# A routing step for the second quarter of the tokens, moved into and right behind the attention loop

**Trace summary.** One profiled execution on the slowest core, in us unless ns is written; L12 is line 12 of the kernel. 1 busy time (PEld: TensorE's weight loads), 2 busy tenths in 40 slices (PEclk: granted clock), 3 DMA queues, 4 the chain that ended last, 5 costly groups with the idle time before them and its releaser, 6 DMA issues.

```text
span 804.3 us, 19173 instructions
## 1 busy us (share of the span) xinstructions
PE 672.8 (84%) x5772; PEld 613.1 (76%) x5773; DVE 547.7 (68%) x1884; ACT 418.1 (52%) x1056; POOL 421.9 (52%) x452
## 2 busy tenths in 40 slices
PE   2449999999998890651599999999999999999994
PEld 1438888888887760541599999999989999999993
DVE  8827667978679589534575776767776776675553
ACT  2626666666856640331455555564665655554552
POOL 2077777777666758777214443445344434444334
PEclk9559999999999975565699999999999999999998
DMA  9991555256211312469524242332423423112111
GB/s 293 278 248 47 142 148 136 66 131 194 89 35 44 129 53 84 149 216 305 172 80 126 61 171 79 106 131 86 158 62 112 143 104 118 61 59 93 54 60 49
DMA packets 90102, 97.93 MB, mean 122 GB/s; under 512 B 10027, under 2 KB 79029, under 8 KB 89900
## 3 DMA queue, kind: packets, MB, share of 16 engines
q1 hardware_dynamic: 71548, 62.39, 25.7%
q0 software_dynamic: 18480, 34.66, 13.6%
HBM read 81.85 MB, written 31.13 MB: 140 GB/s over the span
## 4 chain that ended last, share of the span: by engine, by line
PE 75%; DVE 10%; ACT 5%; issue 4%; DMA 3%; POOL 2%; SPq 1%; POOLq 0%; DVEq 0%; ACTq 0%
PE psE L1500 16%; PE psY L1294 9%; PE psE L1502 8%; PE psH L1490 8%; PE psH L1489 8%; PE psH L1491 8%; PE psQ L1283 4%; PE psQ L1304 4%; PE codes L1257 3%; PE psT L1266 2%; PE psH L1473 2%; ACT xT L1581 1%; DVE stats L676 1%; POOL expert_in L545 1%; PE psL L1334 1%
## 5 line engine op out<-in xcount | busy, mean ns | idle before, releaser
L517 POOL DMA_INDIRECT nbr<-xn_rows,idx x160 | 163.9, 1024 | 93.8 <-issue 81.4
L1500 PE MATMUL psE<-w_parts,h_hi 128*128 128x512 f32 x552 | 202.6, 400 | 0.0
L1745 ACT ACTIVATE z_all<-psH,b1T 128x384 f32<-128x384 f32 x192 | 112.3, 585 | 163.8 <-PE psH L1491 163.8
L1197 DVE TENSOR_TENSOR h_lo<-z_all,h_hi 128x384 fp32r<-128x384 f32 x192 | 106.6, 558 | 96.2 <-ACT h_hi L1746 92.1
L1502 PE MATMUL psE<-w_parts,h_lo 128*128 128x256 f32 x552 | 154.7, 280 | 0.0
L601 POOL DMA_INDIRECT out<-y_out,tok_now x72 | 74.4, 1034 | 114.3 <-DVE y_out L1173 98.2
L1489 PE MATMUL psH<-x_hi,w_hi 128*128 128x384 f32 (+2 forms) x384 | 125.3, 326 | 3.9 <-DVE x_lo L1152 2.2
L1490 PE MATMUL psH<-x_lo,w_hi 128*128 128x384 f32 (+2 forms) x384 | 125.8, 328 | 0.0
L1491 PE MATMUL psH<-x_hi,w_lo 128*128 128x384 f32 (+2 forms) x384 | 125.2, 326 | 0.0
L1500 PEld LDWEIGHTS psE<-w_parts,h_hi 128*128 128x128 f32 x552 | 103.7, 188 | 19.1
L1746 ACT ACTIVATE h_hi<-psH,b1T 128x384 fp32r<-128x384 f32 x192 | 111.1, 579 | 0.0
(11 more groups left out here) (353 smaller groups left out, 1157.6 us busy)
## 6 DMA issues: line engine op xcount, KB each, us to landing
w_raw<-in_L_ffn_W SPq DMA_DIRECT2D x16, 1024.0 KB, 5.6
x_in<-expert_in SPq DMA_DIRECT2D x25, 390.0 KB, 3.5
adj_even<-in_adj SPq DMA_DIRECT2D x4, 2048.0 KB
late<-in_adj SPq DMA_DIRECT2D x4, 2048.0 KB
expert_in<-pad_row SPq DMA_DIRECT2D x8, 520.0 KB
x_all<-in_x SPq DMA_DIRECT2D x4, 1024.0 KB, 9.2
xn_rows<-z_all SPq DMA_DIRECT2D x4, 1024.0 KB
out<-x_all SPq DMA_DIRECT2D x4, 1024.0 KB, 6.7
```

What stands on the lines that cost most here:

```text
L517: pool.indirect_dma_start(nbr[:, u * K + k, :], None, xn_rows, bass.IndirectOffsetOnAxis(ap=idx[:, u, k:k + 1], axis=0), bounds_check=ROW0 ...
L1197: dve.tensor_tensor(h_lo[:, hc, :], h_f[:, hc, :], h_hi[:, hc, :].bitcast(F32), ALU.subtract).then_inc(hl_ready, 1)
L1500: pe.matmul(psE[:, q, :], h_hi[:, hc, m], w2_parts[:, b, hc].rearrange("p s c -> p (s c)"), start=(hc == 0), stop=False)
L1745: act.activation(h_f[:, hc, :], psH[:, hc % RING, 0:T], ACT.Relu, bias=b1T[:, e * HC + hc:e * HC + hc + 1])
```

**Old kernel.**

| what | value |
|---|---|
| time, median of 3 runs | 804.33 us (804.25 to 804.75) |
| the profiled execution's own time | 806.01 us |
| its span in the trace | 804.3 us |
| PE, DVE, ACT, POOL busy | 672.8, 547.7, 418.1, 421.9 us |
| the attention loop's last copy ends | at 275.7 us |
| the first expert matmul starts | at 391.6 us |

**Computes.**

```python
def reference(x, adj, Wq, Wk, Wv, W_router, W1, b1, W2, b2):   # x: 4096 x 256
    x = x + _L0_gnn_ref(_layernorm(x), adj, Wq, Wk, Wv)         # attention over the few neighbours in adj
    x = x + _L0_ffn_ref(_layernorm(x)[None], W_router, W1, b1, W2, b2)[0]
    return x

def _L0_gnn_ref(s, adjacency, Wq, Wk, Wv):
    q, k, v = s @ Wq.T, s @ Wk.T, s @ Wv.T
    mask = adjacency.T
    attn = softmax(where(mask, q @ k.T, -1e30), axis=1)
    return where(mask, attn, 0.0) @ v

def _L0_ffn_ref(x, W_router, W1, b1, W2, b2):                   # 8 experts, top 2
    probs = softmax(x_flat @ W_router)
    topk_p, topk_i = top_k(probs, 2)
    combine = (one_hot(topk_i, 8) * (topk_p / topk_p.sum(-1))[..., None]).sum(1)
    for e in range(8):
        out += combine[:, e:e + 1] * (relu(x_flat @ W1[e] + b1[e]) @ W2[e] + b2[e])
```

**Patch.** The second quarter's transposes, copies and logits are made in the loop's steps 25 to 31 and right behind them, in the way of the first quarter (both through one PSUM buffer, `psX1`). On VectorE the second quarter's routing stands ahead of the plan of the packed tile; the part of the plan that sets the number of rounds, and the fourth quarter's shares, go behind the one-hots. TensorE makes the second quarter's ranks ahead of the flags' ranks, and packs the extra tile in one piece. The flags of 16 tiles instead of 8 are made early, and four of the twelve sums steps move (steps 26 to 29 become 27, 29, 30, 31).

```diff
-SUMS = tuple(EARLY + n for n in (0, 1, 2, 3, 6, 7, 8, 9, 14, 15, 16, 17))
+SUMS = tuple(EARLY + n for n in (0, 1, 2, 3, 6, 7, 8, 9, 15, 17, 18, 19))
-        early_XT = [psRT[:, C:2 * C], psX1[:, 0:C]]
+        early_XT = [psX1[:, 0:C], psX1[:, 0:C]]
...
# VectorE, plan_rounds
-                planning(dve.tensor_scalar(keep[:, QT:NT], flag[:, QT:NT], -1.0, 1.0, ALU.mult, ALU.add))
-                planning(dve.tensor_scalar(hide[:, QT:NT], flag[:, QT:NT], HIDE, None, ALU.mult))
-                shares(3, 3 * QT, NT)
                 dve.wait_ge(ranked, 1)
                 planning(dve.tensor_copy(based[:], psT[:, C:C + 2]))
                 planning(dve.tensor_scalar(rank[:], ranks[:, 0], based[:, 0:1], None, ALU.add))
+
+            def plan_rest():
                 planning(dve.tensor_reduce(rounds_f[:, 0:1], psT[0:1, 0:P], AX.X, ALU.max))
...
# VectorE, behind the loop
             dve.sem_inc(routep_step[1], ROUTEP)
+            route(1)
             plan_rounds()
             one_hots(0)
+            plan_rest()
+            shares(3, 3 * QT, NT)
             deviation_of(2, 0)
-            route(1)
...
# TensorE, in and behind the loop
+                if t > SECOND:
+                    logit_of(1, t - SECOND - 1)
+                if t >= SECOND:
+                    rows_transposed(1, t - SECOND)
                 if t == CHOOSE + 1:
                     ranks_of(0)
+            logit_of(1, QT - 2)
+            rows_transposed(1, QT - 1)
             project(NT - 2, NT)
+            logit_of(1, QT - 1)
             weigh(NT - 1, GT - 1)
             project(NT - 1, NT)
...
+            ranks_of(1)
             pe.wait_ge(flagged, 1)
...
-            logits(1)
-            pack_part(0, 0, NT // 2)
-            ranks_of(1)
-            pack_part(0, NT // 2, NT)
+            pack_tile(0)
             logits(2)
...
# ScalarE, in and behind the loop
+                if t > SECOND:
+                    rows_turned(1, t - SECOND - 1)
                 step(t, t % GT)
+            act.wait_ge(x2_ready, 2 * QT + 2)
+            norm_rows(1, 1, QT - 1)
+            rows_turned(1, QT - 2)
             act.wait_ge(z_ps, NT - 1)
             act.copy(z_all[:, NT - 2, :], psQ[:, C:2 * C]).then_inc(z_copied, 1)
+            rows_turned(1, QT - 1)
+            scores_out(1)
...
-            route(1, 1)
             root(2, 0)
```

More of the change, by code:

```diff
@@ L901, in planning @@
                 dve.wait_ge(plan_step, plan_n[0])
+            FLAGGED = 2 * QT
             def first_flags():
-                w = slice(0, QT)
-                seen = z[:].rearrange("p c t e -> p (c t e)")[:, 0:QT * K].rearrange("p (t k) -> p t k", k=K)
+                w = slice(0, FLAGGED)
+                seen = z[:].rearrange("p c t e -> p (c t e)")[:, 0:FLAGGED * K].rearrange("p (t k) -> p t k", k=K)
                 planning(dve.tensor_scalar(seen, vals_all[:, w, 0:K], 0.25, None, ALU.is_ge))
@@ L941, in plan_rounds @@
                 planning(dve.tensor_scalar(sched[:, 2], tile_n[:, 0:NT], rounds_f[:, 1:2], None, ALU.mult))
+                planning(dve.tensor_scalar(keep[:, FLAGGED:NT], flag[:, FLAGGED:NT], -1.0, 1.0, ALU.mult, ALU.add))
+                planning(dve.tensor_scalar(hide[:, FLAGGED:NT], flag[:, FLAGGED:NT], HIDE, None, ALU.mult))
                 dve.drain().then_inc(rounds_known, 1)
@@ L1320, in rows_transposed @@
             def rows_transposed(q, u):
-                home_XT = psXT if q else early_XT
+                home_XT = psXT if q > 1 else early_XT
                 pe.wait_ge(xg_ready, q * QT + u + 1)
-                if u >= 2:
+                if u >= 2 or q == 1:
                     pe.wait_ge(xgT_ready, q * QT + u - 1)
@@ L1609, in route @@
                 act.wait_ge(norm_ready, q + 1)
[L1610 to L1613, removed]
                 for u in range(QT + 2):
-                    if u < QT and q != 1:
+                    if u < QT:
                         norm_rows(q, b, u)
```

**Effect.** Run time went up by 1.3%.

The changed kernel takes 813.58 us, median of 4 runs (812.37 to 814.71), where 804.33 us was measured before (4 runs, 804.25 to 804.75): a ratio of 1.0127, 95% interval 1.0099 to 1.0155, slower. Ratios here are the ones on record with their intervals; the quotient of two medians differs a little from them (here 1.0115). The profiled execution took 814.71 us, with a span of 813.0 us.

What follows compares the result with a forecast made beforehand. VectorE's chain to the first expert matmul was taken as the bound: packed codes 5 to 6 us later, with about 1 us of slack, start the expert stage some 4.5 us later, giving 808.8 us, range 804.8 to 811.5.

Steps and rivals of the forecast that it cites:

- VectorE's chain has hardly more than 1 us to spare: From packed codes to first expert matmul: VectorE leads to the packed places at 377.60 us, with about 1 us of slack.
- GpSimd starts some 8 us earlier, and its lead is lost: Second quarter's scatters: places at about 285 us start GpSimd some 8 us earlier; waiting for later places loses that.
- Logits at about 277.5 us: Loop's tail: second quarter's logits complete at about 277.5 us, with some 2 us of extra TensorE work in the loop.
- routing takes 7.0 us and is done at 284.5: Second quarter's routing on VectorE, behind its logits: takes 7.0 us, to 284.5; flags and ranks follow, to 288.
- First one-hots and the packing's start at about 289.6, codes at about 300: Behind flags and ranks: packing starts at 289.6 us instead of 282.27, 7.3 later; codes at about 300, 5 to 6 later.
- The clock stays high and the lists come sooner (802.3 us): Other side: packing ends at 295 us, weights and lists come 2 us sooner, 802.3 us; faster by over 0.2% had 0.13.
- the 4.5 us that were forecast: Start of the expert stage: some 4.5 us later, with about 1 us of slack in VectorE's chain, giving 808.8 us.

**Why the prediction was only partly right.**

The kernel was forecast slower, 808.8 us, within 804.8 to 811.5; it is slower, 813.58 us, outside that range. The main cause of the outcome: the packed codes, from which a chain on VectorE, ScalarE and TensorE runs to the expert stage, come 9.8 us later (304.12 instead of 294.33 us), and the first expert matmul 9.3 us later. They come later because the loop's tail on TensorE, on which both logits and ranks of the second quarter wait, is stretched by a pause and by half clock behind it, and because the one-hots now stand behind that quarter's routing on VectorE.

How much each of the two is worth shows when they are undone. With the tail mended and the new order kept the kernel took 810.25 us, 5.2 more than the 805.09 us before on its chip, where the whole change costs 9.25: the tail is about half of the loss, clear of noise. With the old order put back and the stretched tail kept it took 812.99, no gain that is clear of noise. With both undone and only the earlier logits kept it took 805.67 us against 803.41. With the new order and the logits still made behind the loop it took 814.78, so the order is enough for a loss of this size when the logits are late. In the changed kernel, where they are early, the order's own part is some 2.7 us by the traces, and the times do not tell that from noise.

- *VectorE's chain has hardly more than 1 us to spare.* It held. Codes 9.8 us later gave a first expert matmul 9.3 us later, so the slack was about half a microsecond.
- *GpSimd starts some 8 us earlier, and its lead is lost.* The lead was 3.9 us, since the places came at 289 us and not at 285. It was lost as forecast: 4.33 us of waiting for the third quarter's places, 7.88 us for the packed ones.
- *Logits at about 277.5 us, after 2 us of extra work in the loop and a transpose ahead of the last two projections; routing takes 7.0 us and is done at 284.5.* This is the step that failed, by the size of one term. The transpose and logits were seen to stand ahead of the projections, but they were priced as work and not as a wait. TensorE, which works in order, stood still for 2.57 us until ScalarE had finished its last step and copied the rows, and ran at a granted clock of 0.51 for the next 9.35 us, where it had 1.00 before the pause. The logits were read at 280.12 us, 2.6 later than forecast; VectorE then waited 2.83 us for ranks that stood behind the last weighing (4.62 us instead of 2.52) and projection, so that routing took 8.9 us instead of 7.0 and was done at 289. The 4.5 us missed here (2.6 of logits, 1.9 of routing) are nearly all of the 4.8 us by which the forecast fell short.
- *First one-hots and the packing's start at about 289.6, codes at about 300.* Both came some 4 us later (293.75 and 304.12), by the step above. The interval between them was right: the packing took 10.4 us to its reading, forecast 10.7. Its first matmuls ran at half clock as forecast (0.50 from 293.75 to 298.80 us). The reason given was that TensorE idles before them, and it did, for 4.04 and 2.13 us; but in the kernel before they ran at 0.50 too, behind a stretch in which TensorE was busy for 5.94 of 6.24 us.
- *The clock stays high and the lists come sooner (802.3 us).* It did not happen.

The forecast had no pause in the tail. With the last logits moved behind the loop's last weighing and projection, which takes the pause out, the loss of 5.2 us is about the 4.5 us that were forecast. With the tail as in the change, but ten spare matmuls in the pause, which did useless work for 4.48 us, the kernel took 810.16 us; the weighing behind them took 2.48 us and the clock stayed at 1.00. TensorE had no less work ahead of the logits, and still time was gained: the lower clock behind the pause counts. The Trainium skill, page "TensorE: Matmul & The Clock Gate", section "What's actually happening", says that "the default state is throttled, and activity releases the throttle". By that the spare matmuls should help, and the trace agrees: 1.00 with them, 0.51 without.

The extra work inside the loop's steps costs 1.2 to 1.4 us, where some 2 were forecast. It shows between the query's matmuls in step 24 and the weighing in the last step, if executions are compared whose clock did the same. In the kernel before this took 43.8 us (223.43 to 267.24), and in the changed one 45.2 (224.06 to 269.24), as with the tail mended and with the spare matmuls; in these four executions the granted clock falls for a while in one step (0.70 from 233.0 to 238.6 us before, 0.73 from 233.0 to 239.3 after). In three others it is 1.00 there. Of these, the kernel with the new order and its logits still behind the loop took 42.5 us (222.04 to 264.58), and the two that have the extra work took 43.7 (221.41 to 265.10 with the old order put back, 223.43 to 267.11 with the tail mended as well). Why the clock falls there in some executions and not in others stays open.

**What to carry to other kernels.**

Before work is moved ahead on one engine, look at who else waits behind it in program order. Here VectorE's plan and one-hots were put behind a result of TensorE and ScalarE. The chain that they lead had about half a microsecond to spare, and GpSimd, the engine that gained, kept its lead only until it waited for that chain. A small matmul group put into an in-order queue can cost more by its wait than by its work (2.57 us of waiting and 0.90 of work here); ask for its operand's producer and where that stands in its own queue. And a pause of TensorE may be paid twice, once as the pause and again as half clock behind it; in one kernel here a pause of 3.02 us was not.

**What the runs showed of the hardware.**

A pause of 2.57 us in a stretch of otherwise full clock was followed by 9.35 us at 0.51; the same pause of 2.57 us came with the same slow weighing (4.61 us) in a second kernel, at a granted clock of 0.50 from 270.80 to 280.28 us, and useless work in its place kept the clock at 1.00.

Not every pause does that, and a pause is not needed for it. In the kernel with the old order put back and the stretched tail, TensorE's timeline has a longer pause within the packing, and the window behind it is at full clock (the columns are the window's length, busy time of PE, PEld, DVE, ACT and POOL, granted clock, DMA share and GB/s):

```profile
295.97 0.43 PE L1351 MATMUL psRT<-oh,tri 128*128 128x64 f32 x2 [3.02 <-DVE oh L1023]
...
295.97:300.30 4.33, 4.33 (x36) 2.49 (x37) 2.22 (x10) 0.00 (x0) 0.34 (x1) 1.00 0.01 2
```

In the kernel before the change, windows show the lower clock behind a stretch in which TensorE was busy nearly all the time, with small transposes and logits:

```profile
276.00:282.24 6.24, 5.94 (x47) 5.20 (x46) 5.61 (x18) 3.00 (x9) 5.02 (x5) 0.93 0.28 96
282.24:288.16 5.92, 5.92 (x29) 2.33 (x29) 5.15 (x21) 3.29 (x6) 3.53 (x3) 0.50 0.22 78
```

So the runs show what the clock did, and no rule by which the length of a pause alone would tell it.

An indirect transfer of GpSimd stretched beside some of VectorE's operations on two-byte data, and not beside others. In the profile after, VectorE's timeline shows one that has two tensor inputs (here the same tensor twice):

```profile
315.70 4.49 DVE L784 SCALAR_TENSOR_TENSOR adj_even<-adj_even,run 128x4096 f16<-128x4096 f16 x1
```

GpSimd's timeline of the same kernel:

```profile
316.73 4.33 POOL L528 DMA_INDIRECT nbr<-xn_rows,idx_more  x1 [0.30 <-issue]
321.36 1.00 POOL L528 DMA_INDIRECT nbr<-xn_rows,idx_more  x1 [0.30 <-issue]
```

The gather next to that operation takes 4.33 us and ends at 321.06, soon after it; the next one takes 1.00 us. In the kernel before, the same operation (4.49 us from 305.89) stands beside a scatter, which takes 4.42 us where its neighbours take 0.97, and the first gather, with no such operation beside it, takes 0.99. The maximum that VectorE finds in the same data right after (4.43 us from 320.22, one tensor input) stretches none. The Trainium skill, page "SBUF — State Buffer", section "SBUF: two separate sides", says that VectorE and GpSimd share a port pair of SBUF, the memory on the chip, and that a VectorE operation with two inputs there holds it for the whole instruction against a GpSimd operation that reads SBUF, which is blocked meanwhile. The trace fits that: the operation with two inputs stretched the transfers, the one with a single input did not.
